# Image attention, token attention and a mixture of experts: a new order of every engine's work, and a router with stationary columns

**Trace summary.** One profiled execution on the slowest core, in us unless ns is written; L12 is line 12 of the kernel. 1 busy time (PEld: TensorE's weight loads), 2 busy tenths in 40 slices (PEclk: granted clock), 3 DMA queues, 4 the chain that ended last, 5 costly groups with the idle time before them and its releaser, 6 DMA issues.

```text
span 353.2 us, 6353 instructions; the slowest of 8 cores (347.6 to 353.2 us)
## 1 busy us (share of the span) xinstructions
PE 334.9 (95%) x2342; PEld 304.1 (86%) x2342; DVE 233.6 (66%) x610; ACT 171.8 (49%) x313; POOL 59.2 (17%) x56
## 2 busy tenths in 40 slices
PE   6699999899999999999999999989999999979996
PEld 6578989678899999987989998868999999768886
DVE  2685578898888885857745784733770734987544
ACT  2276852265675514336774323349864566233330
POOL 2102000350022320017300010032210100250050
PEclk9999999999999999999999999999999999998999
DMA  5620214543555142094135314192100000900191
GB/s 124 118 76 0 76 46 105 142 112 92 148 130 133 40 107 74 14 178 110 33 98 142 99 43 131 27 161 56 58 3 3 0 2 8 228 7 1 46 243 74
DMA packets 27631, 29.03 MB, mean 82 GB/s; under 512 B 7184, under 2 KB 20944, under 8 KB 27600
## 3 DMA queue, kind: packets, MB, share of 16 engines
q1 hardware_dynamic: 22912, 24.10, 28.0%
q10 hardware_dynamic: 4688, 4.53, 5.5%
HBM read 13.80 MB, written 2.23 MB: 45 GB/s over the span
## 4 chain that ended last, share of the span: by engine, by line
PE 59%; DVE 13%; SPq 12%; DMA 6%; issue 4%; ACT 2%; POOL 2%; ACTq 1%; DVEq 0%; POOLq 0%
PE total L1053 11%; PE total L991 10%; SPq L374 10%; PE total L1109 6%; DMA e0T<-combine_scratch 3%; PE slot L893 3%; PE slot L887 3%; PE slot L894 3%; PE slot L896 3%; PE slot L889 2%; PE slot L888 2%; DMA e0T<-blocks 2%; PE slot L1041 2%; DVE blocks L1442 2%; PE slot L1002 2%
## 5 line engine op out<-in xcount | busy, mean ns | idle before, releaser
L991 PE MATMUL total<-e0T,imageT 128*128 128x128 f32 x512 | 61.2, 276 | 3.2 <-DMA e0T<-blocks 3.2
L991 PEld LDWEIGHTS total<-e0T,imageT 128*128 128x128 f32 x512 | 59.0, 192 | 5.3 <-DMA e0T<-blocks 2.7
L1053 PE MATMUL total<-x,e 128*128 128x128 f32 x512 | 60.4, 275 | 0.0
L1053 PEld LDWEIGHTS total<-x,e 128*128 128x128 f32 x512 | 59.3, 192 | 0.8
L609 ACT ACTIVATE e<-slot,negmax 128x1024 f32<-128x1024 f32 x32 | 35.6, 1113 | 27.5 <-DVE negmax L1434 20.4
L1434 DVE TENSOR_REDUCE negmax<-slot 128x1 f32<-128x1024 f32 x32 | 38.8, 1216 | 15.0 <-PE slot L896 14.2
L1513 DVE TENSOR_TENSOR e0T<-silu,slot 128x512 f32<-128x512 f32 x32 | 21.7, 684 | 24.4 <-ACT silu L666 24.3
L666 ACT ACTIVATE silu<-slot 128x512 f32<-128x512 f32 x32 | 19.0, 598 | 33.6 <-PE slot L889 29.1
L482 POOL TENSOR_TENSOR e0T<-e0T 128x512 f32<-128x512 f32 x16 | 21.4, 1368 | 78.5 <-DMA e0T<-combine_scratch 78.5
L1109 PE MATMUL total<-routed_down,e0T 128*128 128x128 f32 x256 | 32.5, 281 | 0.9 <-POOL e0T L482 0.9
L1109 PEld LDWEIGHTS total<-routed_down,e0T 128*128 128x128 f32 x256 | 31.0, 196 | 1.7 <-POOL e0T L482 1.5
(11 more groups left out here) (209 smaller groups left out, 623.5 us busy)
## 6 DMA issues: line engine op xcount, KB each, us to landing
e0T<-blocks SPq DMA_DIRECT2D x160, 64.0 KB, 2.0
e0T<-combine_scratch SPq DMA_DIRECT2D x24, 256.0 KB, 6.8
image<-in_x SPq DMA_DIRECT2D x8, 256.0 KB, 4.3
imageT<-in_x_tokens SPq DMA_DIRECT2D x4, 512.0 KB, 6.2
e0T<-blocks ACTq DMA_DIRECT2D x32, 64.0 KB, 2.2
out<-tokens SPq DMA_DIRECT2D x8, 256.0 KB, 2.6
e0T<-combine_scratch ACTq DMA_DIRECT2D x8, 256.0 KB, 7.3
e<-in_L_ffn_W_gate SPq DMA_DIRECT2D x1, 256.0 KB, 6.7
```

The source lines that it names most:

```text
L991: last = eng.matmul(total[k][:, tile(j)].rearrange("p (a j) -> p a j", a=QUADS), imageT[n % 2][:, m, :], exps[:, m], start=(m == 0), stop= ...
L1053: last = eng.matmul(total[k][:, tile(j)], e1[:, t, tile(i)], x1[n % 2][:, t, :], start=(t == 0 and j == 0), stop=(t == T - 1 and j == TK - ...
```

**Timings so far.**

| | before |
|---|---|
| median of 3 executions | 352.38 us (351.13 to 387.83) |
| profiled execution, its own time | 354.9 us |
| span of its slowest core, and of all cores | 353.2 us; 347.6 to 353.2 us |
| TensorE (PE) busy | 334.9 us, 95%, 2342 matmuls |
| VectorE (DVE) busy | 233.6 us, 66%, 610 instructions |
| ScalarE (ACT) busy | 171.8 us, 49% |
| GpSimd (POOL) busy | 59.2 us, 17% |
| chain that ended last | PE 59%, DVE 13%, SyncE's queue 12%, DMA 6%, issue 4% |

**Reference program.**

```python
# L0: group norm, then attention over the 1024 pixels of an image
h = _group_norm(x, gn_w, gn_b).reshape(B, C, H * W)
q, k, v = jnp.split(jnp.einsum('oc,bcn->bon', qkv_w, h) + qkv_b[None, :, None], 3, axis=1)
attn = softmax(jnp.einsum('bcn,bcm->bnm', q, k) * C ** -0.5)
x = x + (proj_w @ jnp.einsum('bcm,bnm->bcn', v, attn) + proj_b)
t = _to_tokens(x)                               # (32, 1024, 128)
# L1: attention by squared cosines of the normalised tokens
y = _ln_t(t)
yn = y / (norm(y) + 1e-12)
t = t + softmax((yn @ yn.T) ** 2) @ y
# L1: mixture of experts, 8 experts of width 64, the best 2 of each token
z = _ln_t(t)
shared = silu(z @ shared_gate) * (z @ shared_up) @ shared_down
probs = softmax(z @ router)
combine = probs at its two largest entries, 0 elsewhere
gate, up = silu(z @ W_gate[e]), z @ W_up[e]
t = t + shared + sum_e combine[:, e] * ((gate * up) @ W_down[e])
```

**Patch.** Four things change.

- The calls in the programs of all engines and the list `USES` are put in another order; what each call does is the same but for the router.
- SyncE issues the load of the second image and of the first tokens ahead of the experts' weights, and the first tokens' load waits for the first image to land.
- TensorE runs 13 warm-up multiplications where it ran 16: 9 ahead of the first group means, and 4 between the later steps of the opening. VectorE's padding of `shared_down` and `shared_hidden` becomes its first work.
- The router keeps its 16 columns, set in 128 columns of which the others are zero, stationary, and 256 tokens move in each of 8 matmuls. A window that slides over the padding places the 16 columns in the band of 32 partitions that belongs to the 32 tokens taken from each tile. The result, 128 partitions by 256, is turned by VectorE in blocks of 32 x 32 before the two parts are added.

```diff
-        router_parts = sb("router_parts", [P, 2, EXPERTS], F32R)
-        router_high = sb("router_high", [P, 2, EXPERTS], F32R)
+        router_parts = sb("router_parts", [P, 2 * P - 32], F32R)
+        router_high = sb("router_high", [P, 2 * P - 32], F32R)
+        expert_rows = sb("expert_rows", [P, T, 32])
...
             def load_tokens(n):
+                if n == 0:
+                    eng.wait_ge(image_loaded[K - 1], 16)
...
             load_image(0)
             load_group()
-            load_experts()
             load_image(1)
             load_tokens(0)
+            load_experts()
+            load_tokens(1)
             load_image(2)
-            load_tokens(1)
             move_blocks(1, 0, 1)
+            move_blocks(1, 0, 3)
             move_blocks(1, 0, 0)
-            move_blocks(1, 0, 3)
...
                 slot = fill(n, "router")
-                for t in range(T):
-                    dst = slots[slot][:, 0, t * 2 * EXPERTS:(t + 1) * 2 * EXPERTS]
-                    eng.matmul(dst, x2_hi[:, tile(t)], router_parts[:, :, :].rearrange("p a e -> p (a e)"),
-                               start=True, stop=False)
-                    last = eng.matmul(dst, x2_lo[:, tile(t)], router_high[:, :, :].rearrange("p a e -> p (a e)"),
-                                      start=False, stop=True)
+                dst = slots[slot][:, 0, 0:T * 32].rearrange("p (t i) -> p t i", i=32)
+                for part, parts, moving in ((0, router_parts, x2_hi), (1, router_high, x2_lo)):
+                    by_band = moving[:, :].rearrange("p (t a i) -> p a t i", a=QUADS, i=32)
+                    for a in range(QUADS):
+                        last = eng.matmul(dst, parts[:, P - 32 - 32 * a:2 * P - 32 - 32 * a], by_band[:, a],
+                                          start=(part, a) == (0, 0), stop=(part, a) == (1, QUADS - 1))
                 last.then_inc(slot_filled[slot], 1)
...
             warm_up(9)
-            warm_up(2)
-            warm_up(3)
-            warm_up(1)
-            warm_up(1)
             group_means(0)
             fold_queries()
+            warm_up(2)
+            warm_up(1)
             first_fold()
+            warm_up(1)
             first_shift()
...
                 if i == 0:
                     eng.wait_ge(weights_loaded, 16 * WEIGHT_LOADS)
-                    eng.memset(router_high[:, 1, :].bitcast(F32), 0.0)
-                    eng.tensor_copy(router_high[:, 0, :], router_sb[:, :])
+                    eng.memset(router_high[:, :].bitcast(F32), 0.0).then_inc(padding_set, 1)
+                    eng.memset(router_parts[:, :].bitcast(F32), 0.0).then_inc(padding_set, 1)
+                    eng.wait_ge(padding_set, 4)
+                    eng.tensor_copy(router_high[:, P - 32:P - 32 + EXPERTS], router_sb[:, :])
...
-                summands = slots[slot][:, 0, 0:T * 2 * EXPERTS].rearrange("p (t a e) -> p t e a", a=2, e=EXPERTS)
                 eng.wait_ge(slot_filled[slot], before + 1)
-                eng.tensor_reduce(raw_logits[:, :, :], summands, AX.X, ALU.add).then_inc(slot_read[slot], 1)
+                eng.transpose(expert_rows[:, :, :].rearrange("p t j -> p (t j)"), slots[slot][:, 0, 0:T * 32])\
+                   .then_inc(slot_read[slot], 1)
                 eng.wait_ge(slot_read[slot], before + 1)
+                summands = expert_rows[:, :, 0:2 * EXPERTS].rearrange("p t (a e) -> p t e a", a=2)
+                eng.tensor_reduce(raw_logits[:, :, :], summands, AX.X, ALU.add).then_inc(combine_step, 1)
...
+            pad_shared()
             channel_half(0, 0)
             first_image_lo(0)
             channel_half(0, 1)
...
             first_diagonals()
-            clear_mirror_sums()
             group_shift(0)
             first_fold_lo()
-            pad_shared()
             first_shift_read()
...
             cosine_lo(1, 0)
-            divide(2, 1)
+            normed1_half(1, 0)
             logits_less_max(0)
...
```

More of the change, by code:

```diff
@@ L395, in _ @@
             load_image(3)
-            move_blocks(1, 3, 2)
+            load_tokens(2)
+            move_blocks(2, 0, 2)
             move_blocks(2, 0, 0)
-            move_blocks(2, 0, 2)
-            load_tokens(2)
+            move_blocks(2, 0, 3)
             move_blocks(2, 0, 1)
-            move_blocks(2, 0, 3)
             move_blocks(2, 1, 0)
+            move_blocks(2, 1, 1)
+            move_blocks(2, 1, 3)
+            move_blocks(2, 2, 1)
             move_blocks(2, 1, 2)
[L404 to L407, removed]
+            move_blocks(2, 3, 1)
             move_blocks(2, 3, 3)
             move_blocks(2, 2, 2)
-            move_blocks(2, 3, 1)
+            move_blocks(2, 3, 0)
             move_blocks(2, 3, 2)
+            load_tokens(3)
             spread_store(0)
             spread_load(0, 0, 0)
-            load_tokens(3)
             spread_load(0, 1, 0)
@@ L535, in _ @@
             ln2_powers(0)
-            weigh(0, 0, 0)
             bias_tokens(3)
-            for i in range(1, 4):
+            for i in range(0, 4):
                 weigh(0, 0, i)
@@ L744, in _ @@
                 read_turned(i)
-            exp0(0, 4)
-            exp0(0, 5)
+            for i in range(4, 7):
+                exp0(0, i)
+            h_high(1, 0, 1)
+            read_turned(4)
+            read_turned(5)
             scale_values(1)
[L748 to L751, removed]
             exp0(0, 7)
@@ L788, in _ @@
             move_blocks(2, 2, 0)
+            scale_values(3)
             exp0(2, 6)
@@ L809, in _ @@
             exp1(1, 0)
-            exp0(3, 0)
-            exp0(3, 1)
+            for i in range(0, 3):
+                exp0(3, i)
             exp1(1, 1)
-            exp0(3, 2)
             exp0(3, 3)
-            for i in range(2, 5):
+            for i in range(2, 6):
                 exp1(1, i)
             exp0(3, 4)
-            exp1(1, 5)
             exp0(3, 5)
@@ L838, in _ @@
             spread_load(1, 1, 0)
+            spread_load(1, 1, 1)
             gate_silu(1, 0, 3)
-            spread_load(1, 1, 1)
             gate_silu(1, 1, 0)
             exp1(2, 0)
-            gate_silu(1, 1, 1)
             exp1(2, 1)
-            gate_silu(1, 1, 2)
-            gate_silu(1, 1, 3)
+            for i in range(1, 4):
+                gate_silu(1, 1, i)
             for i in range(2, 7):
@@ L849, in _ @@
             cosine_hi(3, 0)
+            cosine_hi(3, 1)
             exp1(2, 7)
-            cosine_hi(3, 1)
-            for i in range(0, 5):
+            for i in range(0, 4):
                 exp1(3, i)
             normed2_hi(2)
+            exp1(3, 4)
             exp1(3, 5)
@@ L865, in _ @@
             gate_silu(2, 0, 3)
-            for i in range(0, 4):
+            for i in range(0, 3):
                 gate_silu(2, 1, i)
             normed2_hi(3)
+            gate_silu(2, 1, 3)
             logit_exps(3)
@@ L1150, in _ @@
             queries(1)
+            attend(0, 3)
             project_shift(1)
             turn_weights(6)
-            attend(0, 3)
             turn_weights(7)
-            for i in range(0, 4):
+            for i in range(0, 3):
                 scores(1, i)
-            for i in range(4, 7):
-                attend(0, i)
+            attend(0, 4)
+            scores(1, 3)
+            attend(0, 5)
+            attend(0, 6)
             project_attended(0, 0)
@@ L1212, in _ @@
             route(0)
-            attend(2, 5)
             shared(0)
-            attend(2, 6)
-            attend(2, 7)
+            for i in range(5, 8):
+                attend(2, i)
             turn_combine(0)
             project_attended(2, 0)
+            expert(0, 0, 0)
             project_attended(2, 1)
-            for i in range(0, 4):
+            for i in range(1, 4):
                 expert(0, 0, i)
@@ L1226, in _ @@
             down(0, 0, 0)
-            scores(3, 0)
-            scores(3, 1)
+            for i in range(0, 3):
+                scores(3, i)
+            gram(1, 1)
             down(0, 0, 1)
+            scores(3, 3)
             down(0, 0, 2)
-            scores(3, 2)
-            gram(1, 1)
-            scores(3, 3)
             down(0, 0, 3)
@@ L1247, in _ @@
             context_tile(1, 2)
+            gram(1, 7)
             context_tile(1, 3)
             scores(3, 6)
-            gram(1, 7)
-            context_tile(1, 4)
             scores(3, 7)
-            for i in range(5, 8):
+            for i in range(4, 8):
                 context_tile(1, i)
             turn_cosine(2, 0)
-            turn_cosine(2, 1)
             for i in range(0, 4):
                 attend(3, i)
+            turn_cosine(2, 1)
             turn_normed2(1)
@@ L1272, in _ @@
             expert(1, 1, 0)
-            expert(1, 1, 1)
             down(1, 0, 0)
             gram(2, 1)
+            expert(1, 1, 1)
+            down(1, 0, 1)
+            gram(2, 2)
+            down(1, 0, 2)
             expert(1, 1, 2)
-            for i in range(1, 4):
```

(85 more changed lines are left out.)

177 lines of the change are left out of this document (87 added, 90 removed).

**After the run.** Faster: a run takes 1.6% less time than it did.

The changed kernel took 346.99 us in the median of 4 executions (346.35 to 347.57), against 352.82 us for the kernel before on the same chip. The ratio is 0.9844, with a 95% interval of 0.9822 to 0.9866: 5.5 us less. One of the four executions of the kernel before took 387.83 us, in a slower state that the ratio leaves out; gains in us are worked out from such ratios, and not from two medians.

A forecast was written before the change was run, and what follows sets the result against it. The prediction took TensorE to bound the kernel. From 352.4 us it subtracted 3.5 for the router, 2.6 for the opening and 0.3 for the new order, giving 346.0 us, range 342.5 to 350.0.

The forecast's parts named there:

- TensorE bounds the kernel, so what shortens its stream comes off the end nearly whole: Whole kernel: TensorE is busy for 334.9 of 353.2 us, so shortening its stream or starting it earlier cuts the time.
- The router: 3.5 us: TensorE's router matmuls: about 0.9 us per router where it was 1.79, saving 0.9 us four times, 3.5 us.
- the extra 0.5 us: VectorE at each router: a turn of 256 columns and one more step, some 0.5 us per image, with room at 66% busy.
- The strided moving operand costs nothing: New router matmuls on TensorE: the strided moving operand was taken to cost nothing extra, with matmuls following by 0.11 us.
- The opening: 2.6 us, shifting all later work: Start of the kernel: earlier means and moved padding shift all later work of all engines forward by 2.6 us.
- 1.7 us for earlier means: Opening: with 9 warm-ups ahead instead of 16, the first group means start about 1.7 us earlier than 9.13 us.
- 0.9 for the padding out of the way: Opening: the 0.91 us padding memset before the first queries' bias, moved ahead of the first image's arrival, saves 0.9 us.
- The new order: 0.3 us: Elsewhere in the kernel: some 8 us of TensorE waits between 60 and 345 us; little net expected, 0.3 us won.
- The feared wait for a transfer: SyncE's queue: a transfer delays combine weights or blocks; one 11.50 us wait wholly on the path would give 357.5 us.

**Why the prediction was right, and which of its terms were mis-sized.**

The prediction said 346.0 us with a range of 342.5 to 350.0, and the kernel took 346.99 us. The main cause of the measured 5.5 us is the new router together with the new opening: with these two and the second image and first tokens loaded ahead of the experts' weights, but every other call in its old order, the kernel took 348.47 us, ratio 0.9864 (0.9838 to 0.9889), which is 4.8 of the 5.5 us. By the mean span of the eight cores over all executions, which varies less than the slowest core, it is 4.4 of 6.0 us, and the new order brings the other 1.6. The prediction had given router and opening 6.1 of its 6.4 us.

That the sum came out within 1 us is in part luck. By the mean spans the router by itself is worth 1.4 us where the sum had 3.5, the opening by itself 1.1 where it had 2.6, and the order 1.6 where it had 0.3; the remaining 1.9 us appear only where router and opening are together and the loads are reordered, a gain for which the sum had no term. Two terms too large were made up by one too small and one that was missing.

**TensorE bounds the kernel, so what shortens its stream comes off the end nearly whole.** The first half holds: busy for 96% of the span after, and 65% of the chain that ended last. "Nearly whole" does not. With the router alone TensorE's busy time fell by 3.1 us and the time by 1.2 us (ratio 0.9967, 0.9946 to 0.9987), the mean span by 1.4. The rest came back as waits: in one core TensorE's idle time from 120 to 240 us rose from 0.8 to 2.0 us, as it waited 1.0 us for products of GpSimd where it hadn't before. Where the rest is lost on the other cores wasn't traced. An engine that is busy for 95% is fed by others that were timed to it.

**The router: 3.5 us.** The mechanism was right and the size too large, in two places. The matmuls of a router take 1.05 us instead of 0.9, as the first four follow by 0.14 us, so four routers save 3.0 us (1.79 less 1.05, times four). And the end doesn't get all of it: 1.2 us by itself, 2.5 us (uncertain by 1.0) when it is taken out of the changed kernel; the mean spans give 1.4 and 1.6 us. One loss can be named, in the changed kernel alone. VectorE's turn of 256 columns, 0.45 us per image, and the added step behind it lie in the chain to the combine weights, and TensorE's wait for those of the last image is 1.1 us with the new router and 0.5 with the old one. The prediction had seen the extra 0.5 us and written it off against VectorE's 66% busy share; in the new order what counted was its place in the chain, not the share. In the old order TensorE doesn't wait for these weights at all. "The strided moving operand costs nothing" was nearly so: 0.12 to 0.14 us a matmul against 0.11.

**The opening: 2.6 us, shifting all later work.** The sum had 1.7 us for earlier means and 0.9 for the padding out of the way. The second holds: TensorE's wait ahead of the first scores fell from 1.2 to 1.5 us by core to at most 0.4. The first holds where the image lands early: the means start at 7.24 to 7.27 us on four cores of the changed kernel, where they started at 9.13 on the core that the prediction read. On the other four the image lands later and they start at 8.3 to 8.6, so the mean gain is 1.4 us.

What the prediction missed comes behind the means. Before, the first scores start 6.6 us behind them on every core; after, 5.7 to 5.9 us behind them on three cores, and 6.8 to 7.1 on five, whose matmuls run at half pace for a time. On four of the five the image had landed late, TensorE had idled for 0.8 to 1.5 us behind its 9 warm-ups, and the granted clock fell to 0.50. The Trainium skill's page "TensorE: Matmul & The Clock Gate", section "What's actually happening", says that the gate follows how busy the array has lately been; the trace agrees, with busy time of 0.86 in 2 us followed by a granted clock of 0.50, and of 1.00 where 13 warm-ups kept TensorE busy up to the means. On the fifth core the image was early and TensorE didn't idle, and why its matmuls kept half pace until about 12.6 us stays open. So the first scores come at 12.9 to 13.1 us on three cores and at 14.4 to 15.5 on five, 1.5 us earlier in the mean, and the slowest core counts. By itself the opening measured 0.9987 (0.9953 to 1.0021), at most 1.7 us, and 1.1 us of mean span. The missing step is that there are eight openings and that the warm-ups ahead of the means were also a cover for a late image and a slow start. The cover isn't worth its price here, though: with 13 warm-ups ahead of the means no core's matmuls ran at half pace behind them, one late core began its scores 1.3 us earlier, and the kernel took 347.44 us, ratio 0.9851 against 0.9844.

**The new order: 0.3 us.** The slowest core can't tell this from the truth: the changed kernel is 0.7 us faster than the one with all of the change but the order, uncertain by 1.2. The mean span can, and the term was too small: 1.6 us, uncertain by 0.9. TensorE's idle time between the first scores and its last matmul fell from 7.5 to 5.5 us. The order removes the one large wait behind 300 us that the prediction didn't single out. Before, TensorE waited 2.0 us for VectorE's last normalisation, and on six of eight cores its clock then fell to 1.2 GHz for some microseconds; after, this wait is gone, and the stage around it, from the first expert of the second half of image 2 to TensorE's last matmul, takes 40.5 us where it took 42.1 with everything but the order and 43.3 before. The feared wait for a transfer didn't come: in the profiled execution of the changed kernel TensorE waited on no core for longer than 1.4 us for moved blocks (up to 1.8 before), and for no longer than 0.9 us for a product of GpSimd behind a spread of combine weights.

**The normalisation.** It took 4.05 us in the kernel before, with GpSimd's multiplications beside it, and 2.18 us after, in a gap between them. The Trainium skill's page "SBUF — State Buffer", section "SBUF: two separate sides", calls the port pair of VectorE and GpSimd an exclusive lock that is held for a whole instruction. The trace agrees: two VectorE instructions of the eight took 1.30 us where the usual one took 0.34, and a GpSimd multiplication takes 1.3. Moving the normalisation ahead of two weighings, alone, brought 0.6 us (ratio 0.9983, 0.9969 to 0.9997) on the slowest core and 1.2 us of mean span, and not 1.5: it met more of GpSimd's work and grew to 4.52 us, so TensorE's wait fell from 2.0 to 1.3 us where 0.8 was expected.

**What stays open.** The router alone and the opening alone add up to 1.7 us, and together with the new place of the experts' weights they give 4.8 us; the gap of 3.1 us is larger than the uncertainty of about 1.7. By the mean spans the gap is 1.9 us, uncertain by 1.0. Either the loads' order brings it, or the two help one another; the loads' order by itself wasn't tried, and neither view has a trace for it. Against the second speaks that the router is worth 1.4 us of mean span without the new opening and loads and 1.6 with them and the new order. Against the first speaks that with the loads reordered TensorE reached the third image's scores no earlier than with the opening alone (79.7 against 78.9 us, one execution each). And what the order is worth by itself at an undisturbed clock stays without a ratio: in nine of nine executions of the order alone, 370.5 to 374.3 us, some cores ran at a lowered clock. None of the changed kernel's four executions did, and the prediction had no term for it.

**What to carry to other kernels.**

A cut in the bounding engine's stream is worth its full length only where its feeders have slack: for each place that it brings forward, look up what the engine waits for next, and count an extra step of another engine by its place in that chain, not by that engine's busy share. Where the slowest core varies by more than the effect, compare the mean span of all cores. On several cores, read an opening on every core: an early one shows the best case. Before moving a VectorE instruction, look at what GpSimd does at its new time.

**What the runs showed of the hardware.**

Two levels of lowered clock appeared. The half clock, 0.50, came in the opening of the changed kernel where TensorE had idled for 0.8 to 1.5 us, and in the kernel before behind the wait of 2.0 us for the last normalisation, there on six of eight cores. The order alone showed another. These are stretches of its core 2 while TensorE was busy without a break (us, busy us of PE, PEld, DVE, ACT and POOL, PEclk, DMA share, GB/s):

```profile
140.00:160.00 20.00, 20.00 (x106) 17.64 (x106) 13.35 (x40) 5.67 (x10) 4.93 (x3) 0.83 0.53 104
160.00:300.00 140.00, 140.00 (x889) 131.87 (x888) 71.19 (x202) 66.18 (x128) 17.07 (x10) 0.81 0.24 55
```

The granted clock was at 1.00 up to 140 us, then at 0.81 up to 300, and this core ended at 367.8 us where core 6 beside it ended at 348.2. The cores came into it in pairs (0 and 1, 2 and 3, and so on), others in each execution. The Trainium skill's page "TensorE: Matmul & The Clock Gate", section "Seeing it yourself", tells of a peak-current limiter of 13/16, which is 0.8125, on a whole die once three of its cores run dense matmuls. The level agrees with the trace's 0.81. The rest differs here: all eight cores were busy in every execution, most executions of the other kernels showed none of it, and it took pairs and not a die. Why the order alone fell into it nine times out of nine wasn't found out.
